# The order of four pieces of TensorE work in one slot of an attention loop

**Trace summary.** One profiled execution on the slowest core, in us unless ns is written; L12 is line 12 of the kernel. 1 busy time (PEld: TensorE's weight loads), 2 busy tenths in 40 slices (PEclk: granted clock), 3 DMA queues, 4 the chain that ended last, 5 costly groups with the idle time before them and its releaser, 6 DMA issues. The chain is left out here.

```text
span 4303.7 us, 100470 instructions
## 1 busy us (share of the span) xinstructions
PE 4114.9 (96%) x36439; PEld 3298.8 (77%) x36439; DVE 2893.3 (67%) x5862; ACT 2166.5 (50%) x3119; POOL 2503.5 (58%) x997
## 2 busy tenths in 40 slices
PE   6799979999999999999999998889999999999997
PEld 3477758888888888888888887767777787787876
DVE  6465559999989989999899996734444443344333
ACT  5322248888878888888888885311111111111111
POOL 1332259999999999999999996500000053136312
PEclk8799979999999999999999999989999999999999
DMA  8444389999999999999999986921100021012100
GB/s 291 171 167 152 142 287 348 326 346 333 331 317 336 326 343 337 347 332 335 323 348 338 337 317 211 307 61 38 50 29 29 30 79 64 30 54 88 56 30 30
DMA packets 320838, 905.33 MB, mean 210 GB/s; under 512 B 40016, under 2 KB 146528, under 8 KB 251056
## 3 DMA queue, kind: packets, MB, share of 16 engines
q1 hardware_dynamic: 309584, 867.45, 59.0%
q0 software_dynamic: 11104, 36.02, 2.7%
HBM read 792.18 MB, written 111.16 MB: 210 GB/s over the span
## 5 line engine op out<-in xcount | busy, mean ns | idle before, releaser
L940 POOL TENSOR_TENSOR unit<-unit,mask 128x1920 f32<-128x1920 f32 x512 | 1962.1, 3877 | 156.5 <-DMA unit<-in_bias 82.5
L1096 DVE CUSTOM_DVE_ANT_0 unit<-score_ps,unit 128x1024 f32<-128x1024 f32 x1024 | 1247.4, 1218 | 143.2 <-PE score_ps L961 84.4
L1037 ACT ACTIVATE unit<-unit,neg_max 128x2048 f32<-128x2048 f32 x512 | 1027.8, 2007 | 19.3 <-DVE neg_max L1111 19.3
L976 PE MATMUL turn_ps<-eye,unit 128*128 128x128 f32 x8192 | 999.8, 276 | 0.9 <-ACT unit L1037 0.6
L976 PEld LDWEIGHTS turn_ps<-eye,unit 128*128 128x128 f32 x8192 | 915.1, 142 | 104.3 <-DVE probs_t L1118 29.1
L1044 ACT COPY probs_t<-turn_ps 128x512 f32<-128x512 f32 x1280 | 720.0, 584 | 352.9 <-PE turn_ps L976 352.9
L1607 PE MATMUL ff_fp<-ff_ht,w 128*128 128x512 f32 x3072 | 764.6, 397 | 20.3 <-DVE ff_ht L1714 12.9
L1619 PE MATMUL ff_acc<-w,ff_hid 128*128 128x512 f32 x3072 | 758.4, 396 | 1.2 <-DVE ff_hid L1725 1.2
L1607 PEld LDWEIGHTS ff_fp<-ff_ht,w 128*128 128x128 f32 x3072 | 574.5, 188 | 164.1 <-DVE ff_ht L1714 13.3
L1619 PEld LDWEIGHTS ff_acc<-w,ff_hid 128*128 128x128 f32 x3072 | 576.9, 188 | 141.7 <-issue 1.6
L961 PE MATMUL score_ps<-k_stack,q_stack 128*128 128x512 f32 x2048 | 622.0, 425 | 43.6 <-DVE part_max L1096 27.5
(11 more groups left out here) (216 smaller groups left out, 3205.4 us busy)
## 6 DMA issues: line engine op xcount, KB each, us to landing
unit<-in_bias SPq DMA_DIRECT2D x512, 1024.0 KB, 9.9
mask<-mask_dram SPq DMA_DIRECT2D x128, 512.0 KB, 8.0
q_stack<-q_dram SPq DMA_DIRECT2D x512, 64.0 KB, 5.5
k_stack<-k_dram SPq DMA_DIRECT2D x128, 256.0 KB, 7.9
mask_dram<-mask_bf SPq DMA_DIRECT2D x32, 512.0 KB, 3.9
q_dram<-qk_parts SPq DMA_DIRECT2D x32, 512.0 KB, 3.1
k_dram<-qk_parts SPq DMA_DIRECT2D x32, 512.0 KB, 2.8
ff_res<-x_dram SPq DMA_DIRECT2D x16, 1024.0 KB, 5.7
```

Source lines behind the costliest of these rows:

```text
L940: nc.gpsimd.tensor_tensor(unit[u][:, 0:POOLED], unit[u][:, 0:POOLED], mask[r % 2][:, 0:POOLED], ALU.add).then_inc(unit_masked, 1)
L976: last = nc.tensor.transpose(at[:, kk * P:(kk + 1) * P], src[:, keys], keep.eye[:])
L1037: nc.scalar.activation(unit[u][:], unit[u][:], ACT.Exp, bias=neg_max[:, u:u + 1], accum_out=total[:, t, h:h + 1]).then_inc(exp_done, 1)
L1096: nc.vector.tensor_tensor_reduce(out=unit[u][:, cols], in0=score_ps[half][:], in1=unit[u][:, cols], scale=1.0, scalar=LOWEST, op0=ALU.add, ...
```

**Old kernel.**

- time, median of 3 runs: 4293.38 us (4289.64 to 4297.3)
- profiled execution: its time, its span: 4305.39 us, 4303.7 us
- mean granted TensorE clock: 0.975
- TensorE (PE) busy: 4114.9 us, 96%
- VectorE (DVE) busy: 2893.3 us, 67%
- GpSimd (POOL) busy: 2503.5 us, 58%
- ScalarE (ACT) busy: 2166.5 us, 50%

**Task.**

```python
scores = jnp.einsum('bhqd,bhkd->bhqk', q / math.sqrt(HEAD_DIM), k)
scores = scores + attention_bias
scores = jnp.where(src_mask, -jnp.inf, scores.astype(jnp.float32))
probs = jax.nn.softmax(scores, axis=-1).astype(v.dtype)
ctx = jnp.einsum('bhqk,bhkd->bhqd', probs, v)
```

**Patch.** In a slot of TensorE, the product with V now stands right behind the scores, then the inverse totals, and the turn of the exponents comes last. The inverse totals are handled one slot later than before (`- HG` in place of `- HG + 1`). The other engines' programs are untouched.

```diff
                     if not end:
                         scores(s0 + j // HG, g, par, (j // HG) % 2, j % HG)
+                    m = j - PV_LAG
+                    if not (begin and m < 0) and not (end and m >= 0):
+                        weigh(s0 + m // HG, (m // HG) % 2, m % HG)
+                    m = j - LAG - HG
+                    if m % HG == 0 and not (begin and m < 0) and not (end and m >= 0):
+                        turn_inverse(s0 + m // HG, (m // HG) % 2)
                     m = j - LAG
                     if not (begin and m < 0) and not (end and m >= 0):
                         turn(s0 + m // HG, (m // HG) % 2, m % HG)
-                    m = j - PV_LAG
-                    if not (begin and m < 0) and not (end and m >= 0):
-                        weigh(s0 + m // HG, (m // HG) % 2, m % HG)
-                    m = j - LAG - HG + 1
-                    if m % HG == 0 and not (begin and m < 0) and not (end and m >= 0):
-                        turn_inverse(s0 + m // HG, (m // HG) % 2)
```

**Predicted.** TensorE was taken to pace the attention, VectorE close behind. A loop of about 4.4 us plus 0.2 per slot gave 4.62 us against 4.02, 0.6 us in each of 512 slots, 307 us: 4600 us, range 4500 to 4690.

**Outcome.** New time over old: 1.1056, so slower.

| | before | after |
|---|---|---|
| time, median | 4291.51 us (4288.13 to 4297.3, 4 runs) | 4751.03 us (4748.26 to 4755.21, 4 runs) |
| span of the profiled execution | 4303.7 us | 4747.1 us |
| units in 1,400 us of attention (half additions / 2) | 348.5 | 286.5 |
| time of a slot there | 4.02 us | 4.89 us |
| DMA share there | 0.99 | 0.81 |

The ratio is 1.1056, with a 95% interval of 1.1035 to 1.1077 (the two medians alone give 1.107): slower by some 10.6%. The forecast was 4600 us, 4500 to 4690.

The account below looks back on a forecast made before the run.

Parts of the forecast that it names:

- TensorE paced the attention, closely followed by VectorE: Attention before the change: TensorE's pieces sum to about 3.95 us per slot, VectorE's half additions to 4.02 us.
- VectorE had 0.2 us of slack and would wait some 0.8 us for block 1: VectorE's copy between half additions: 0.2 us of slack, block 1 comes 1.0 us later, so it waits about 0.8 us.
- the loop takes about 4.4 us: TensorE and VectorE, each slot: score half, product, turn to block 1, copy, addition and semaphores close a loop of about 4.4 us.
- The second score half: Loop term on TensorE: the second half of the scores takes 0.43 to 0.5 us.
- The turn up to block 1: Loop term on TensorE: the turn as far as block 1 takes 1.05 us.
- The forecast of 4.62 us for the mean slot: Mean attention slot after the change: loop plus 0.2 us for the step's head, 4.62 us against 4.02.
- the head of a step costs another 0.8 us: Once in four slots: inverse totals, first product's wait and a bank add 0.8 us, 0.2 per slot.
- the wait of the first product for the normalisation: Head of a step: the product, now early, starts some 0.5 us later than the scores would let it.
- the inverse totals cost 0.22 us, as said: Once in four slots on TensorE: the inverse totals, now ahead of the turn, add 0.2 us.
- their bank: Once in four slots: a further 0.1 us may go to the bank of the inverse totals.
- The other side: VectorE settles later behind the scores, slack absorbs block 1: about 4285 us; chances 0.03 for faster, 0.04 for the same.

**Why the direction and mechanism held, and the size did not.**

**The main cause.** Moving the product with V ahead of the turn put it inside a loop of two engines that each work in fixed order: second score half (TensorE), product, turn to block 1, copy of block 1 (VectorE), second half addition (VectorE), next second score half. In the changed kernel one round of it, and with it a slot, took 4.68 us, where TensorE's own work in a slot is 3.85 to 3.9 us; only the slot at the head of a step took longer, 5.5 us on average, as a step's first product waits for the normalisation. With VectorE's copy of block 1 moved behind the second addition, and TensorE left in the changed order, the kernel took 4415.5 us; with blocks 0 and 1 of the turn (and the inverse totals) put back ahead of the product it took 4304.13 us, 1.0022 (1.0011 to 1.0033) of before. So at least 336 of 457 us are the loop's; the other 122 go with the first product's waits, 0.98 us a step in the kernel with the copy moved. Putting the product behind the first two turned blocks took away both.

**That TensorE paced the attention, closely followed by VectorE: right.** In 1,400 us of before TensorE was busy for 1388.5 us and VectorE for 1281.8. Without waits the changed order runs at 3.85 us per slot. TensorE's work did not grow; after the change it idled 301.9 us ahead of score matmuls. Its busy time rose from 4114.9 to 4240.6 us for the same 36,439 matmuls, 120.4 us of it at the scores: the records of a group overlap, and two groups of two overlap less than one of four, so this is no added work.

**That VectorE had 0.2 us of slack and would wait some 0.8 us for block 1: close.** From 1000 to 2400 us VectorE idled 266.0 us for turned blocks in 286 slots, 0.93 us in each. In the whole kernel it idled 471.2 us ahead of its copies, against 3.5 before. The Trainium skill, "TensorE: Matmul & The Clock Gate", section "Architectural detail: the array is 16× 32×32, not 1× 128×128", states that ScalarE and VectorE are strict FIFO. The trace agrees for VectorE: in one slot of the changed kernel it idled 0.94 us until it took block 1 at 1804.85 us, although the scores of the second addition, the next in its program, had been written by 1802.78.

**That the loop takes about 4.4 us: the step that failed, by its size.** It took 4.68. Two terms of the sum were too small. The second score half was put at 0.43 to 0.5 us, and it took 0.65 us from its start to that of the product. The turn up to block 1 was put at 1.05, although the prediction's own reading of the rows was 1.1, and took 1.13. The products (1.01), the copy (0.61), the addition (1.22) and the semaphore (0.06) were within 0.04 us each. The forecast of 4.62 us for the mean slot has the loop at 4.42; the 0.26 us that it lacked come back in every slot, 133 us in 512.

Both terms had been read off the old order, where TensorE did not stop and where another piece stood behind or ahead. The traces tell these causes apart. From the third of four score matmuls it was 0.46 us to the turn in the kernel before (1802.05 to 1802.51), and 0.56 us to the product with VectorE's copy moved, where TensorE did not stop (1807.30 to 1807.86): 0.10 us belong to the product as the next piece. The further 0.09, to 0.65, belong to the restart after the wait. ScalarE took block 0 at 0.63 us after the turn's start where the turn stood behind the scores (1802.51 to 1803.14), and at 0.69 where it stood behind a product (1803.72 to 1804.41), with a stop in the slot or without one: 0.06 us belong to the place of the turn. So more than half of the miss came from the new neighbours and the rest from the stop.

**That the head of a step costs another 0.8 us: right, on average.** Over 1,400 us it was 0.8 us (5.5 against 4.68). In one slot looked at closely it was 0.94: the wait of the first product for the normalisation, put at 0.5, was 0.71 us (1.36 us from the second scores to the product, against 0.65); the inverse totals cost 0.22 us, as said; their bank, put at 0.1, cost 0.02. That slot waited longer than most: TensorE idled 0.65 us for the normalisation there, and 0.52 us on average (37.1 us in 71.5 steps).

**How the sum comes to 4751.** Between the profiled executions the loss was 443.4 us where 307 were forecast: 136 us more, of which the loop has 133. Of the other 15 of the 151 us by which 4600 was short, 12 come from the base: the 4.02 us of a slot before the change were read from an execution of 4305.39 us, and the 307 us were added to the median of 4293.38. The range of 4500 to 4690 had room for 0.18 us per slot upward, less than the 0.26 us that the loop alone was short.

**The other side, that VectorE settles behind the scores and its slack absorbs the late block: did not happen.** The second scores wait for the second addition in every slot, 0.56 us each time in the slots looked at, so VectorE could not fall back without taking TensorE along.

**What looked like the cause and was not.** GpSimd's idle time ahead of its additions, mostly for DMA, rose from 156.5 to 591.6 us, the largest row of waits in the attention. With blocks 0 and 1 ahead of the product and the release of the bias loads as late as in the changed kernel, it was 55.0 us in 1,400, against 306.6 in the changed kernel and 61.1 before. The DMA engines fell from a share of 0.99 to 0.81: they had time to spare. ScalarE's idle time for turned blocks rose from 352.9 to 552.8 us; with VectorE's copy moved, ScalarE got its block 0 as late as in the changed kernel, and 336 us of the loss were gone all the same.

**A gap that repeats.** The Trainium skill, "Perfetto Trace Analysis", section "Optimization Strategy", says that the same gap repeating on the engine that should be saturated can mean too few buffers in SBUF or PSUM. Here TensorE's 0.56 us in each slot were such a gap, but the two kernels that took it away, by moving VectorE's copy or by putting blocks 0 and 1 first, had the same buffers and banks: here the order made it. Whether one more buffer for the scores would have hidden it was not tried.

**What to carry to other kernels.**

When two engines feed each other in fixed program order, write down the loop: from each wait to the instruction that ends it, back through that engine's program, until you are where you began. A piece that is moved between two stations of that loop costs its full length as soon as the loop exceeds the busiest engine's own sum, though nobody has more work. Look at the position of the first block that the other engine needs, not at that of the whole group, and size each piece as it runs after a stop and behind its new neighbour, with a margin upward. One slot of a timeline can be a long one; the count of slots in a long stretch gives the mean.

**What the runs showed of the hardware that was not expected.**

- A pair of score matmuls that restarted after a wait held the product back for 0.65 us (1802.06 to 1802.71), while the last two of four without a wait held it back for 0.56 us (1807.30 to 1807.86, with the copy of block 1 moved): about 0.1 us for the restart. With the old order put back in one slot of four, the looped slot behind it, whose second scores had not stopped, took 4.6 us and the others 4.69.
- The price of a change between kinds of matmul depends on the pair, and on what stood ahead of it. From four scores to the turn it was 1.03 us, to the product 1.10; from a turn of 16 behind the scores to the product 1.86 us (1802.51 to 1804.37, kernel before), from one behind the inverse totals 1.93 (1817.31 to 1819.24, old order in one slot of four), and from one behind a product to the scores 1.75 (1809.33 to 1811.08, changed kernel). The sums of the two orders are nearly the same, 3.90 and 3.86 us, and so is that of the order with the turn split in two by the product, 3.84 us, though it has one change more.
- The release of the same engine took different times: 0.06 us from VectorE's addition to the scores that waited for it, in all such waits of 1,400 us, but from its normalisation to the product that waited for it 0.10 us in every second step and 0.29 to 0.39 in the others (0.32 from 1807.78 to 1808.10). What makes up the difference was not tried.
